# Expert layers of a vision tower: second product's weights read from a resident copy in SBUF

### What does this kernel compute?

```python
h = jnp.einsum('td,efd->etf', xt, fc1_w) + fc1_b[:, None, :]
xh, g = (h[..., :F], h[..., F:])
a = jax.nn.gelu(g, approximate=False) * xh * geglu_mult[:, None, :]
yexp = jnp.einsum('etf,edf->etd', a, fc2_w) + fc2_b[:, None, :]
y = jnp.einsum('etd,te->td', yexp, comb)
```

### What does the change do?

The weights of the second product leave the tile's load. `m_down` holds those of all experts, [128, E, 512] floats; the routing phase loads them into the SBUF tensor `wd` ahead of the writes of zeros (3.9 MB in the first layer, 8.4 MB in the second). In the experts phase PE reads the tile's expert number from `te` into a register ahead of the first products of the next tile, and the second product reads `wd` at the address computed from it. SP waits for the activation of the tile four back (`mid_ready`), no longer for its second product. To make room the buffer of zeros has a sixth of its size and each sum is cleared by six stores; `cmp` shares space with `hot_p`.

```diff
--- before.py
+++ after.py
@@ -991,7 +991,7 @@
             "p (t d) -> p t d", t=w), h[:, 2 * g:2 * g + w, :], ALU.add).then_inc(self.b_done, 1)
 
 
-def routing_phase(nc, h, ident, m, lg, comb, te, idcols, wcols):
+def routing_phase(nc, h, ident, m, lg, comb, te, idcols, wcols, wd):
 
 
 
@@ -1010,11 +1010,12 @@
         tile_f, part_f, tile_i = sb("tile_f", [TS, NT, K]), sb("part_f", [TS, NT, K]), sb("tile_i", [TS, NT, K], I32)
         hot_p, hot_t = sb("hot_p", [TS, NT, K, ETILE]), sb("hot_t", [TS, NT, K, 2, M])
         ratio, spare, lost = sb("ratio", [TS, NT, K]), sb("spare", [ETILE, 1]), sb("lost", [ETILE, M])
-        zero = sb("zero", [P, m.NR * D // P])
+        zero = sb("zero", [P, m.NR * D // P // 6])
         count, tok = sb("count", [TS, ETILE]), sb("tok", [TS, NT])
         e5 = sb("e5", [TS, 5, E])
         ti = sb("ti", [TS, E], I32)
-        tef, cmp = sb("tef", [1, M]), sb("cmp", [1, M, E])
+        tef = sb("tef", [1, M])
+        cmp = hot_p[0:1].rearrange("p t k e -> p (t k e)")[:, 0:M * E].rearrange("p (m e) -> p m e", e=E)
         desc, real, padslot = sb("desc", [TS, E]), sb("real", [TS, NT]), sb("padslot", [TS, NT, K])
         iot = sb("iot", [1, M])
         tri, ones = sb("tri", [TS, TS]), sb("ones", [TS, TS])
@@ -1025,7 +1026,7 @@
         c_in, own_v, lg_shift, ex_ready = (sem(n) for n in ("c_in", "own_v", "lg_shift", "ex_ready"))
         mask_ready, rank_ps, slots_ready, ones_set, hot_even, hot_odd, hot_w, ids_ps = (sem(n) for n in (
             "mask_ready", "rank_ps", "slots_ready", "ones_set", "hot_even", "hot_odd", "hot_w", "ids_ps"))
-        zeroed, cleared = sem("zeroed"), sem("cleared")
+        zeroed, cleared, wd_in = sem("zeroed"), sem("cleared"), sem("wd_in")
         block = ph.block()
 
         def per_tile(v):
@@ -1041,11 +1042,14 @@
                 sp.dma_start(dst[:], m.A[name]).then_inc(c_in, 16)
             if m.first:
                 add_b2.load(sp)
+            sp.dma_start(wd[:], m.A["down"]).then_inc(wd_in, 16)
+            sp.wait_ge(wd_in, 16)
             sp.wait_ge(zeroed, 1)
             for q in range(2):
-                sp.dma_start(m.sums[q].rearrange("(p n) d -> p (n d)", p=P), zero[:]).then_inc(cleared, 16)
+                for part in range(0, m.NR, m.NR // 6):
+                    sp.dma_start(m.sums[q][part:part + m.NR // 6].rearrange("(p n) d -> p (n d)", p=P), zero[:]).then_inc(cleared, 16)
             sp.dma_start(m.table[NT * TS:], zero[:, 0:D]).then_inc(cleared, 16)
-            sp.wait_ge(cleared, 16 * 3)
+            sp.wait_ge(cleared, 16 * 13)
 
         def hot_tile(eng, t, k):
 
@@ -1119,9 +1123,9 @@
             own(V.tensor_tensor(base, end, tiles, ALU.subtract))
             own(V.tensor_scalar(base, base, float(ETILE), None, ALU.mult))
 
-            own(V.tensor_tensor(cmp[:], end[0:1].unsqueeze(1).to_broadcast([1, M, E]),
+            own(V.tensor_tensor(cmp, end[0:1].unsqueeze(1).to_broadcast([1, M, E]),
                                 iot[:].unsqueeze(2).to_broadcast([1, M, E]), ALU.is_le))
-            own(V.tensor_reduce(tef[:], cmp[:], AX.X, ALU.add))
+            own(V.tensor_reduce(tef[:], cmp, AX.X, ALU.add))
             own(V.tensor_scalar(tef[:], tef[:], float(E - 1), None, ALU.min))
             own(V.tensor_copy(te[:], tef[:]))
             for n in range(NB):
@@ -1204,7 +1208,7 @@
                 add_b2.products(pe)
 
 
-def experts_phase(nc, ident, m, te, idcols, wcols):
+def experts_phase(nc, ident, m, te, idcols, wcols, wd):
 
 
 
@@ -1212,7 +1216,7 @@
     M, E = m.M, m.E
     R = 4
     NI = M // R
-    WC = KC * 2 * F + KC * D + 6
+    WC = KC * 2 * F + 6
     with Phase(nc, f"ex{m.n}") as ph:
         sb, sem = ph.sb, ph.sem
         w = [sb(f"w{r}", [P, WC]) for r in range(R)]
@@ -1234,19 +1238,15 @@
         def up(r, c, f):
             return w[r][:, c * 2 * F + f * P:c * 2 * F + (f + 1) * P]
 
-        def down(r, f):
-            o = KC * 2 * F + f * D
-            return w[r][:, o:o + D]
-
         def col(r, n):
-            o = KC * 2 * F + KC * D + n
+            o = KC * 2 * F + n
             return w[r][:, o:o + 1]
 
         @block.sync
         def _(sp):
             def load(i, r):
                 t = R * i + r
-                free(sp, y_ps, t - 3)
+                free(sp, mid_ready, t - 3)
                 e = sp.value_load(te[0:1, bass.ds(t, 1)], min_val=0, max_val=E - 1)
                 sp.dma_start(w[r][:], m.A["w"][bass.ds(e, 1)].rearrange("o p n -> (o p) n")).then_inc(w_in[r], 16)
 
@@ -1303,28 +1303,34 @@
                                                     start=c == 0, stop=c == KC - 1)
                     last.then_inc(done, 1)
 
-            def down_products(i, r):
+            def expert_of(i, r):
+                return pe.value_load(te[0:1, bass.ds(R * i + r, 1)], min_val=0, max_val=E - 1)
+
+            def down_products(i, r, e):
                 t, q = R * i + r, r % 2
                 pe.wait_ge(mid_ready, t + 1)
                 free(pe, y_ready, t - 1)
                 for f in range(KC):
-                    last = nc.tensor.matmul(py[q][:, 0, 0:D], mid[q][:, f], down(r, f), start=f == 0, stop=f == KC - 1)
+                    last = nc.tensor.matmul(py[q][:, 0, 0:D], mid[q][:, f], wd[:, bass.ds(e, 1), f * D:(f + 1) * D].rearrange(
+                        "p o d -> p (o d)"), start=f == 0, stop=f == KC - 1)
                 last.then_inc(y_ps, 1)
 
             def four_tiles(i, first=False, last=False):
                 for r in range(R):
                     if not (last and r == R - 1):
                         transposes(*((i, r + 1) if r < R - 1 else (i + 1, 0)))
+                    behind = (i, r - 1) if r > 0 else (i - 1, R - 1)
+                    e = None if first and r == 0 else expert_of(*behind)
                     up_products(i, r)
-                    if not (first and r == 0):
-                        down_products(*((i, r - 1) if r > 0 else (i - 1, R - 1)))
+                    if e is not None:
+                        down_products(*behind, e)
 
             transposes(0, 0)
             four_tiles(0, first=True)
             with pe.Fori(1, NI - 1) as i:
                 four_tiles(i)
             four_tiles(NI - 1, last=True)
-            down_products(NI - 1, R - 1)
+            down_products(NI - 1, R - 1, expert_of(NI - 1, R - 1))
 
         @block.scalar
         def _(act):
@@ -1497,11 +1503,11 @@
 
         comb = sb("comb", [m.TS, m.NT, m.C])
         te, idcols = sb("te", [1, m.M], I32), sb("idcols", [ETILE, m.M], U32)
-        wcols = sb("wcols", [ETILE, m.M])
+        wcols, wd = sb("wcols", [ETILE, m.M]), sb("wd", [P, m.E, KC * D])
         with nc.sbuf_tensor(f"moe{m.n}_logits", [m.TS, m.NT, m.E], F32) as lg:
             (moe0_input_phase if m.first else moe1_input_phase)(nc, h, ident, m, lg)
-            routing_phase(nc, h, ident, m, lg, comb, te, idcols, wcols)
-        experts_phase(nc, ident, m, te, idcols, wcols)
+            routing_phase(nc, h, ident, m, lg, comb, te, idcols, wcols, wd)
+        experts_phase(nc, ident, m, te, idcols, wcols, wd)
         combine(h, m, comb)
 
 
@@ -2313,7 +2319,8 @@
         up = W1.transpose(0, 2, 1).reshape(E, KC, P, 2 * F).transpose(0, 2, 1, 3).reshape(E, P, KC * 2 * F)
         down = W2.transpose(0, 2, 1).reshape(E, KC, P, D).transpose(0, 2, 1, 3).reshape(E, P, KC * D)
         cols = np.concatenate([b1, mult], axis=1).reshape(E, 3 * KC, P).transpose(0, 2, 1)
-        a[f"m{n}_w"] = np.concatenate([up, down, cols], axis=2)
+        a[f"m{n}_w"] = np.concatenate([up, cols], axis=2)
+        a[f"m{n}_down"] = down.transpose(1, 0, 2)
     return {k: np.ascontiguousarray(v) for k, v in a.items()}
```

### What did one profiled run look like?

The page is one execution under the profiler, slowest core; times in us unless marked ns, Lnnn a source line. Parts: engine busy times, 40 slices in busy tenths (PEclk is TensorE's granted clock), DMA queues, the critical chain, the costliest instruction groups (busy, mean ns, idle before and its releaser), DMA issues. The chain is left out here.

```text
span 2016.1 us, 37284 instructions
## 1 busy us (share of the span) xinstructions
PE 1409.8 (70%) x13394; PEld 1164.9 (58%) x13394; DVE 1054.2 (52%) x3354; ACT 628.4 (31%) x1582; POOL 691.5 (34%) x621
## 2 busy tenths in 40 slices
PE   0536986983888884661975446999843478888885
PEld 0536764763687773441865334777743468777773
DVE  8973344329133331641369953777446745555554
ACT  0001332112243332110577533666321333322221
POOL 6530000004266776300710020201110657766762
PEclk9995897995599997775988867999855789999996
DMA  1000001001199996333036584545003079999995
GB/s 46 1 1 22 1 1 43 21 28 82 34 289 301 291 287 159 98 102 98 25 119 274 250 297 144 180 139 174 1 15 134 0 234 308 306 282 278 295 283 145
DMA packets 144407, 291.80 MB, mean 145 GB/s; under 512 B 28088, under 2 KB 113796, under 8 KB 141716
## 3 DMA queue, kind: packets, MB, share of 16 engines
q1 hardware_dynamic: 104852, 243.75, 34.8%
q0 software_dynamic: 39424, 46.31, 11.2%
HBM read 209.85 MB, written 80.05 MB: 144 GB/s over the span
## 5 line engine op out<-in xcount | busy, mean ns | idle before, releaser
L1273 POOL DMA_INDIRECT moe_sum<-ex_y,moe_idcols x160 | 255.1, 1594 | 127.7 <-ACT ex_y L1353 84.5
L1759 PE MATMUL bi_ps<-bi_pos,bi_spread 64*32 64x128 f32 x4128 | 140.4, 291 | 90.8 <-ACT bi_spread L1769 48.3
L1302 PE MATMUL ex_pg<-ex_xT,ex_w 128*128 128x128 f32 x1280 | 179.7, 284 | 26.3 <-DMA ex_w<-in_m_w 20.2
L1265 POOL DMA_INDIRECT ex_xg<-moe_rows,moe_idcols x160 | 159.0, 994 | 103.9 <-issue 72.1
L1759 PEld LDWEIGHTS bi_ps<-bi_pos,bi_spread 64*32 64x32 f32 x4128 | 120.6, 116 | 110.8 <-ACT bi_spread L1769 58.5
L1302 PEld LDWEIGHTS ex_pg<-ex_xT,ex_w 128*128 128x128 f32 x1280 | 157.0, 193 | 45.5 <-issue 27.4
L1353 ACT ACTIVATE ex_y<-ex_py,moe_wcols 128x256 f32<-128x256 f32 x160 | 75.8, 474 | 321.4 <-DMA moe_sum<-ex_y,moe_idcols 278.7
L1302 PE MATMUL ex_pl<-ex_xT,ex_w 128*128 128x128 f32 x1280 | 171.2, 277 | 0.0
L1311 PE MATMUL ex_py<-ex_w,ex_mid 128*128 128x256 f32 x640 | 165.4, 381 | 1.0 <-DVE ex_mid L1400 0.6
L1302 PEld LDWEIGHTS ex_pl<-ex_xT,ex_w 128*128 128x128 f32 x1280 | 158.0, 194 | 0.0
L2188 ACT ACTIVATE a_pr<-a_sc,a_nm 128x257 f32<-128x257 f32 x256 | 115.6, 500 | 102.2 <-DVE a_nm L2144 102.1
(11 more groups left out here) (354 smaller groups left out, 2828.8 us busy)
## 6 DMA issues: line engine op xcount, KB each, us to landing
ex_w<-in_m_w SPq DMA_DIRECT2D x160, 771.0 KB, 6.2
a_bt<-attn_bias SPq DMA_DIRECT2D x64, 516.0 KB, 6.0
attn_bias<-bi_T SPq DMA_DIRECT2D x14, 2322.0 KB, 7.9
moe_sum<-rt_zero SPq DMA_DIRECT2D x4, 2304.0 KB, 9.5
pj_yg<-moe_sum POOLq DMA_DIRECT2D x16, 258.0 KB, 10.2
out_yg<-moe_sum SPq DMA_DIRECT2D x16, 256.0 KB, 3.9
ex_xg<-moe_rows,moe_idcols POOLq DMA_INDIRECT x160, 5.5
moe_sum<-ex_y,moe_idcols POOLq DMA_INDIRECT x160, 6.2
```

The lines of the kernel that those rows point to most:

```text
L1265: nc.gpsimd.indirect_dma_start(xg[t % R][:], None, m.table, bass.IndirectOffsetOnAxis(idcols[:, t:t + 1], 0)).then_inc(x_in[t % R], 16)
L1273: nc.gpsimd.indirect_dma_start(m.sums[t % 2], bass.IndirectOffsetOnAxis(idcols[:, t:t + 1], 0), y[t % R][:], None, compute_op=ALU.add).the ...
L1302: last = nc.tensor.matmul(banks[q][:, 0, f * P:(f + 1) * P], up(r, c, f0 + f), xT[q][:, c], start=c == 0, stop=c == KC - 1)
L1759: last = nc.tensor.matmul(ps[s % 4][g * MB:(g + 1) * MB, i // 3, (i % 3) * NBK:(i % 3 + 1) * NBK], spread[s % 2][rw, c, i], pos[rw, table, ...
```

### How long did it take before?

| | |
|---|---|
| median of three, us | 2012.73 (2009.72 to 2020.94) |
| span of the profiled execution, us | 2016.1 |
| PE / DVE / ACT / POOL busy in it | 70% / 52% / 31% / 34% |
| 600 to 700 us (experts, first layer): PE / DVE / POOL busy us | 86.93 / 32.38 (x84) / 68.58 |
| the same stretch: TensorE clock, DMA share, GB/s | 1.00, 0.99, 300 |
| 1700 to 1800 us (experts, second layer): PE / DVE / POOL busy us | 87.13 / 54.61 (x168) / 71.20 |
| the same stretch: TensorE clock, DMA share, GB/s | 1.00, 0.99, 297 |

### What did the forecast say?

The prediction took DMA as the limit before, at about 3.6 us a tile, and PE with its read after, at 3.35 us. Saving 0.25 us x 160 tiles = 40 us gave 1972 us, range 1944 to 2008.

### What happened to the run time?

Change in run time: -2.4%.

| | before | after |
|---|---|---|
| median, us | 2013.74 (4 runs) | 1967.1 (4 runs, 1962.51 to 1968.15) |
| ratio, 95% interval | | 0.9759 (0.9734 to 0.9785) |
| span of the profiled execution, us | 2016.1 | 1960.7 |
| scalings of a result, first layer: first to last, us a tile | 563.1 to 784.1, 3.51 | 560.6 to 761.9, 3.20 |
| the same, second layer | 1635.4 to 1974.0, 3.56 | 1616.0 to 1919.2, 3.19 |

The change is faster by 46.6 us; the forecast was 1972. The pace is the distance of the first from the last of ScalarE's scalings of a result, over the 63 or 95 intervals. (It was read off VectorE's instructions in the prediction as about 3.6.) It gives 201.3 against 221.0 us and 303.2 against 338.6 us, 55 us together, nearly all of the 55.4 us between the two spans. The medians lie closer, 46.6 us apart; the profiled execution of the kernel after is the fastest of its four.

The account below looks back on a forecast made before the run.

Parts of the forecast that it names:

- the cause and the direction: Expert stages: 0.26 MB less per tile takes 0.75 us off the DMA, leaving 2.93 us; faster given 0.86.
- the DMA engines limit before: Expert stages before the change: q0's 1.41 us and the weights' 2.27 us make 3.68 us a tile, the measured pace.
- The floor named for PE: Expert stages after: PE's 2.87 us plus 0.5 us of the expert-number read, 3.35 us a tile, sets the pace.
- its other case: Expert stages: if PE hides the read, POOL's gather and adding store rule at 3.2 us a tile, about 1948 us.
- the pace of before, counted as 3.6: Expert stages before: about 3.6 us a tile over 160 tiles, read off VectorE's instructions.
- The resident weights: Routing phase: the larger load, 8.4 MB in 24 us, and about 13 us of clearing hide in some 90 us.
- The way to the other side: Expert stages: PE drains at each read, 0.95 us and more; 3.8 us a tile, about 2040 us; slower given 0.06.

### Why was the prediction right, and which step missed?

**The main cause.** The change took 46.6 us off (2013.7 to 1967.1) because 256 KB less per tile go through the DMA engines. With those bytes put back and all else of the change kept, the kernel took 2011.7 us, the time of before. That part of the prediction, the cause and the direction, was right. How close its 1972 us came is in part luck, as two misses below show.

**How the bytes reach the time.** The prediction said that the DMA engines limit before, at 3.68 us a tile. The runs show the place where the kernel pays for them. POOL's own work is a gather of 0.99 us and an adding store of 1.59 us with 0.3 us ahead of each, 3.18 us a tile, in both kernels. An adding store also waits until the one two tiles back has landed, as both add to the same sum in DRAM. In two traces that have every landing on record (the kernel with the bytes put back, and one with the gather moved from POOL to SP) the store starts 0.73 to 0.78 us after that landing in nearly all of its longer waits. The kernels before and after have only some landings on record, but all of their longer waits that can be set beside one, 43 and 11, show the same 0.73 to 0.78 us. The page names ScalarE's scaling for many of these waits; in the kernel before it had been over for 2.1 us at least, and for 7.6 us in the median. So a landing longer than two rounds of POOL less this, 6.36 - 0.73 = 5.6 us, makes POOL stand still, unless another wait has already stretched these rounds. Landing of the adding stores, min/median/max, kernel before (80 of 160 on record) and then kernel after (40 of 160):

```profile
DMA to landing us min/median/max: 3.6/6.2/8.3
```

```profile
DMA to landing us min/median/max: 3.6/5.5/6.7
```

Before, 56 of the 80 were over 5.6 us, and POOL idled 127.7 us ahead of its stores; after, 15 of the 40 were over it, the longest at 6.7, and it idled 70.8. With four sums instead of two, so that the wait is on the store four back, the idle time fell to the 48.8 us of bare issuing, and the kernel without the read of the expert number on PE went from 1989.5 to 1935.7 us. That the bytes lengthen the landings is shown by putting them back: 6.1 us in the median and 8.8 at most, and 120.0 us of idle time, at 300 GB/s and a DMA share of 0.99, where the kernel after has 239 GB/s and 0.96. The busy share by itself does not order the kernels: without the read on PE it was 0.87 and 0.88, and POOL waited more than in the kernel after.

Whether the DMA engines were also full before, as the prediction has it, stays open. Full engines would show to POOL as late landings too, and the kernel with the whole load was not run with four sums.

The Trainium skill, "DMA: Bandwidth & Descriptors", section "Anatomy of one DMA — SWDGE (gpsimd) path", puts the fixed part of such a DMA mostly down to the write's receipt from the target memory. By its fit (2.0 us and the bytes at 436 GB/s) the 128 KB of an adding store would be an estimated 2.3 us. In the kernel after the shortest landing was 3.6 us and the median 5.5, counted from the start of POOL's instruction, so here the measured landing decides. The same page of the Trainium skill, under "Rules for kernel authors", has an accumulating DMA wait for the semaphore of an earlier access to the same bytes; this kernel's wait on the store two back is that rule, and the runs here show its price.

**The floor named for PE, the step that missed.** The prediction put PE's round, its time for one tile, at 2.87 us and 0.5 us of the new read of the expert number, 3.35 us, and named that as the new limit. The pace came out at 3.20 and 3.19 us. The read takes 0.62 us of PE's sequencer, and in single tiles PE still kept its 2.87 us; in others 0.7 us stood where the read is. Taking the read away did not help: with it left out the kernel took 1989.5 us, 22 us more. So PE was not the limit, and the term that ruled was POOL's 3.18 us, which the prediction had only as its other case, 3.2 us a tile and 1948 us. Two misses of opposite sign then cancelled in part: the new pace was taken 0.15 us too long, and the pace of before, counted as 3.6, was really 3.51 and 3.56 us. The saving was 0.31 to 0.37 us a tile, not 0.25.

**Why not POOL's 1948.** The prediction took it from 3.6 us a tile before, and some 10 us of that saving were never there, as the pace before was 3.51 and 3.56. And POOL did not reach its own floor: 22 us of its 70.8 us of idle time ahead of the stores are still waits for landings, as the bare gaps come to 48.8. The kernel in which POOL waits for no landing, with four sums, took 1935.7 us; it had no read on PE, and four sums with the read were not tried.

**The resident weights.** Their loading was said to be hidden in the routing phase, and was: 8.4 MB landed in 22 us, and the phase of the second layer took 90.8 us against 90.9.

**The way to the other side.** The prediction's case for a slower kernel, PE draining at each read, 3.8 us a tile and 2040 us, did not come about. A single tile had such a round (3.78 us), the next 2.87.

### What carries over to other kernels?

When several engines go round together, add up each one's issues with the gaps between them, and beside them the loops through a DMA's landing: here two rounds of POOL against the landing of the store two back and the 0.73 us from it to the next start. A saving of bytes can work through the second, and then the idle time ahead of the dependent issue is the number to follow from run to run. Where an instruction waits for several things, the releaser that a page names is inferred and can be the wrong one: set the instruction's start beside each landing and each end in the trace, and make a run that loosens one of the waits.

### What was not expected of the hardware and the schedule?

- Without the 0.62 us read on PE the kernel was 22 us slower (1989.5 against 1967.1 us), and with the read put back but its value unused 1968.9 us. Without it the tiles come in bursts: ScalarE's scalings in the second layer are 3.4 us apart with a deviation of 1.56 us (0.38 with the read), and the weight loads that the tiles' progress sets off have 0.78 us against 0.40. The longest landing of an adding store on record was 7.4 us without the read and 6.7 with it, though the median was no later (5.3 and 5.5 us, 40 landings on record in each). POOL idled 29 us more ahead of its stores, and four sums took these waits away. That PE, free to go at 2.87 us where POOL gives 3.18, makes the bursts, and that a burst delays landings, was only argued; neither was measured by itself.
- With the value unused the scalings were less even (1.16 us) than with the computed address (0.38 us), at the same time within the intervals. Why is open.
- From the landing of an adding store to the start of the POOL instruction that waits for it passed 0.73 us, in nearly all of 136 cases with the gather moved off POOL; in the kernel before it was 0.73 to 0.78 us in 43 of 43.
- A read of one number from SBUF into a register of PE's sequencer took 0.30 us (0.71 at most), and 0.62 us with its two register operations and its assertion.
